# Moving work out of TensorE and VectorE in a fused Mamba, mixture-of-experts and attention kernel

**Profile.** The page is one execution under the profiler, slowest core; times in us unless marked ns, Lnnn a source line. Parts: engine busy times, 40 slices in busy tenths (PEclk is TensorE's granted clock), DMA queues, the critical chain, the costliest instruction groups (busy, mean ns, idle before and its releaser), DMA issues.

```text
span 656.8 us, 13047 instructions
## 1 busy us (share of the span) xinstructions
PE 601.8 (92%) x4536; PEld 557.0 (85%) x4536; DVE 519.5 (79%) x1164; ACT 384.1 (58%) x794; POOL 375.2 (57%) x321
## 2 busy tenths in 40 slices
PE   6479799879989999999999999899999999999998
PEld 5224588469889999999999999899989999999998
DVE  5599578977798889988998899879988896445454
ACT  5886545636658675777567755667476641515230
POOL 1097263559686597869686977597674765000000
PEclk9579699979989999999999999899999999999999
DMA  8733023103021211222030303030304000000000
GB/s 288 247 119 130 1 76 132 65 4 137 3 97 45 85 68 30 113 73 80 9 133 19 133 3 140 13 137 3 141 1 147 3 13 8 15 1 13 1 21 9
DMA packets 18163, 45.31 MB, mean 69 GB/s; under 512 B 2799, under 2 KB 13488, under 8 KB 13746
## 3 DMA queue, kind: packets, MB, share of 16 engines
q1 hardware_dynamic: 18098, 44.49, 19.3%
HBM read 40.02 MB, written 1.31 MB: 63 GB/s over the span
## 4 chain that ended last, share of the span: by engine, by line
PE 79%; DVE 9%; issue 4%; ACT 3%; POOL 3%; DMA 1%; SPq 1%; DVEq 0%; ACTq 0%; POOLq 0%
PE ps L1234 23%; PE ps L1062 15%; PE ps L1063 15%; PE ps L1064 15%; DVE st L925 3%; PE ps L1184 2%; PE ps L1283 2%; POOL st L479 2%; DVE ps L911 2%; DMA inner_ring<-gate_w 1%; PE ps L1120 1%; PE ps L1129 1%; PE ps L1296 1%; DVE X L1026 1%; PE ps L1274 1%
## 5 line engine op out<-in xcount | busy, mean ns | idle before, releaser
L479 POOL TENSOR_TENSOR st<-st,rows_ring 128x512 f32<-128x512 f32 x128 | 165.4, 1296 | 100.5 <-DVE st L925 100.5
L1234 PE MATMUL ps<-down,inner_ring 128*128 128x128 f32 (+1 forms) x1408 | 171.9, 275 | 0.0
L1234 PEld LDWEIGHTS ps<-down,inner_ring 128*128 128x128 f32 (+1 forms) x1408 | 165.8, 191 | 2.2 <-issue 1.4
L713 ACT ACTIVATE sg<-ps 128x512 f32<-128x512 f32 x176 | 104.6, 595 | 106.5 <-PE ps L1064 103.6
L1012 DVE TENSOR_TENSOR inner_ring<-sg,ps 128x512 f32<-128x512 f32 x176 | 118.8, 679 | 51.3 <-PE ps L1064 24.2
L925 DVE TENSOR_TENSOR_SCAN st<-dA,ps 128x512 f32<-128x512 f32 x128 | 155.2, 1214 | 5.1 <-ACT dA L668 2.6
L492 POOL TENSOR_TENSOR yacc<-yacc,st 128x512 f32<-128x512 f32 x96 | 123.1, 1282 | 5.7
L1062 PE MATMUL ps<-xhi,gate_hi 128*128 128x256 f32 x352 | 103.9, 295 | 17.6 <-DVE xlo L962 17.6
L668 ACT ACTIVATE dA<-delta,A 128x255 f32<-128x255 f32 x256 | 105.6, 494 | 1.8 <-POOL delta L471 1.7
L1062 PE MATMUL ps<-xhi,up_hi 128*128 128x256 f32 x352 | 105.3, 299 | 1.4 <-DVE inner_ring L1012 1.4
L1064 PE MATMUL ps<-xhi,gate_lo 128*128 128x256 f32 x352 | 101.2, 287 | 0.0
(11 more groups left out here) (150 smaller groups left out, 888.3 us busy)
## 6 DMA issues: line engine op xcount, KB each, us to landing
rows_ring<-bc SPq DMA_DIRECT2D x32, 1024.0 KB, 4.9
moved_rows<-inner_ring SPq DMA_DIRECT2D x96, 32.0 KB, 1.8
inner_ring<-gate_w SPq DMA_DIRECT2D x1, 1408.0 KB, 8.9
inner_ring<-up_w SPq DMA_DIRECT2D x1, 1408.0 KB, 11.2
down<-down_w SPq DMA_DIRECT2D x2, 512.0 KB, 8.9
out<-X SPq DMA_DIRECT2D x8, 128.0 KB, 1.8
X<-x SPq DMA_DIRECT2D x1, 896.0 KB, 6.0
down<-down_w SPq DMA_DIRECT2D x1, 384.0 KB, 8.3
```

The lines of the kernel that those rows point to most:

```text
L479: nc.gpsimd.tensor_tensor(st[:, i % NST], st[:, i % NST], row, ALU.mult).then_inc(s["m_p"], 1)
L713: nc.scalar.activation(sg[:, k % 2], two(bank_of(q, 2 * j)), ACT.Silu).then_inc(s["f_sg"], 1)
L1234: ins = nc.tensor.matmul(bank_of(q, 2 * NP + e)[:, c * H:(c + 1) * H], act_in, down[0:rows, e, n, :], start=n == 0, stop=n == NB - 1)
```

**Old kernel.**

| | before |
|---|---|
| time, median of 3 | 657.92 us (656.27 to 661.43) |
| profiled execution, own time | 658.64 us |
| its span | 656.8 us |
| busy: TensorE, VectorE, ScalarE, GpSimd | 92%, 79%, 58%, 57% |
| chain that ended last, share of TensorE | 79% |
| GpSimd product of a state with C (128x512) | 128 of 1296 ns |
| busy from 300 to 400 us: TensorE, VectorE, GpSimd | 96.2, 91.3, 77.5 us |

**Reference program.**

```python
x = x + mamba(layernorm(x), ...)      # 16 states, scan over 256 tokens, y = ... ; ssm @ out_w + out_b
x = x + ffn(layernorm(x), router_w, w_gate, w_up, w_down)
x = x + attn(layernorm(x), ...)       # einsum('bne,eh->bnh', u * attn_v, W_out) + b_out
x = x + ffn(layernorm(x), router_w, w_gate, w_up, w_down)

def ffn(x):
    logits = x @ router_w                       # 8 experts
    top_vals, top_idx = top_k(softmax(logits), 2)
    weights = top_vals / sum(top_vals)
    for e in range(8):
        w_e = sum(weights * (top_idx == e), axis=-1)
        out += w_e[:, None] * ((x @ w_up[e] * silu(x @ w_gate[e])) @ w_down[e])
```

**Change tried.** The loads of the fill are issued in another order: gate weights before the projection weights, sequence 1 apart and ahead of the up weights, sequences 2 to 7 later, in a step of their own. The remainders of the up weights (in four parts) and of the uv weights are computed on GpSimd. `out_b` and `b_out` are added to X on GpSimd, where the output projections had a product with a row of ones. The router's products go to one of 16 columns and one of 8 for each half of the tokens, and a reduction on VectorE adds the two halves of the 16 columns. The difference of the two top logits is formed on ScalarE, as the bias of the tanh; the weights are spread on GpSimd. The ring of states is four deep and that of decays eleven. The tables that set the order have other numbers throughout.

```diff
-NDA = 12
-NST = 3
+NDA = 11
+NST = 4
...
-TAPS = {"split_in": -14.04, "lo_in": 2.72, "split_rows": 43.71, "lo_rows": 46.83, "h_table": 3.55}
-WARM = {"m_turn": 8, "m_ph": 2, "m_xp": 16, "sum": 2, "out": 6}
-WEIGHTS = {"split_gate0": 17.8, "split_gate1": 17.85, "lo_gate0": 19.81, "lo_gate1": 22.15, "split_up0": 37.75,
-           "split_up1": 64.87, "split_uv": 75.62, "load_down": 90, "lo_up0": 143.91, "lo_up1": 148.91,
-           "lo_uv": 146.97}
+TAPS = {"split_in": 64.16, "lo_in": 64.9, "split_rows": 159.91, "lo_rows": 162.21, "h_table": 67.55}
+WARM = {"m_turn": 8, "m_ph": 2, "m_xp": 22, "sum": 2, "out": 6}
+WEIGHTS = {"split_gate0": 70.46, "split_gate1": 73.49, "lo_gate0": 74.36, "lo_gate1": 76.36, "split_up0": 82.09,
+           "split_up1": 84.33, "split_uv": 91.4, "load_x": 80.58, "load_down": 90, "lo_up0": 104.43,
+           "lo_up1": 113.81, "lo_uv": 160.34, "lo_up2": 118.86, "lo_up3": 123.42, "lo_rw": 100.12}
...
 @block.sync
-                for sem, dst, src in (("d_xpw", xpw[:], xproj_w), ("d_dtw", dtw[:], dt_w), ("d_outw", outw[:], out_w)):
-                    sp.dma_start(dst, src).then_inc(s[sem], 16)
+                sp.dma_start(gate_raw, gate_w).then_inc(s["d_gate"], 16)
+                sp.dma_start(xpw[:], xproj_w).then_inc(s["d_xpw"], 16)
+                sp.dma_start(dtw[:], dt_w).then_inc(s["d_dtw"], 16)
+                sp.dma_start(tiles(1, 1), seq(1, 1)).then_inc(s["d_x1"], 16)
+                sp.dma_start(up_raw, up_w).then_inc(s["d_up"], 16)
+                sp.dma_start(outw[:], out_w).then_inc(s["d_outw"], 16)
+                sp.dma_start(bias[:], bias_rows.rearrange("o (k h) -> (o k) h", k=2).partition_broadcast(P)).then_inc(s["d_bias"], 16)
...
-                sp.dma_start(tiles(1, S - 1), seq(1, S - 1)).then_inc(s["d_xs"], 16)
-                sp.dma_start(gate_raw, gate_w).then_inc(s["d_gate"], 16)
-                sp.dma_start(up_raw, up_w).then_inc(s["d_up"], 16)
...
+            def load_x(_):
+                sp.dma_start(tiles(2, S - 2), seq(2, S - 2)).then_inc(s["d_xs"], 16)
...
 @block.gpsimd
+            def split_up(k):
+
+                def part(_):
+                    pool.wait_ge(s["w_uh"], k // 2 + 1)
+                    cols = slice(k * HALF // 2, (k + 1) * HALF // 2)
+                    nc.gpsimd.tensor_tensor(up_lo[:, cols], up_raw[:, cols], up_hi[:, cols].bitcast(F32),
+                                            ALU.subtract).then_inc(s["w_ul"], 1)
+                return part
...
+            def m_bias(u):
+                if u == 0:
+                    pool.wait_ge(s["d_bias"], 16)
+                pool.wait_ge(s["m_xm"], u + 1)
+                nc.gpsimd.tensor_tensor(X[:, u], X[:, u], bias[:, 0:1, :].broadcast_to([P, NC, H]), ALU.add).then_inc(s["m_bs"], 1)
+
+            def a_bias(a):
+                pool.wait_ge(s["n_xm"], norms["a", a] + 1)
+                nc.gpsimd.tensor_tensor(X[:, a], X[:, a], bias[:, 1:2, :].broadcast_to([P, NC, H]), ALU.add).then_inc(s["a_bs"], 1)
+
+            def r_weight(q):
+                pool.wait_ge(s["r_w2"], q + 1)
+                pool.wait_ge(s["r_sp"], q + 1)
+                nc.gpsimd.tensor_tensor(spread_w[:], spread_w[:], each(w2[:]), ALU.mult).then_inc(s["r_pw"], 1)
+                pool.wait_ge(s["r_pw"], q + 1)
+                if q > 1:
+                    pool.wait_ge(s["f_x"], COMB * (q - 1))
+                nc.gpsimd.tensor_tensor(wts[:, q % 2], spread_w[:, :, 0], spread_w[:, :, 1], ALU.add).then_inc(s["r_w"], 1)
...
 @block.scalar
             def r_th(q):
                 table("silu")
-                act.wait_ge(s["r_dd"], q + 1)
-                nc.scalar.activation(dth[:], dd[:, :, 0], ACT.Tanh, scale=0.5).then_inc(s["r_th"], 1)
+                act.wait_ge(s["r_top"], NC * (q + 1))
+                nc.scalar.activation(half[:], top8[:, :, 1], ACT.Copy, scale=-0.5).then_inc(s["r_half"], 1)
+                act.wait_ge(s["r_half"], q + 1)
+                for c in range(NC):
+                    ins = nc.scalar.activation(dth[:, c:c + 1], top8[:, c, 0:1], ACT.Tanh, bias=half[:, c:c + 1], scale=0.5)
+                ins.then_inc(s["r_th"], 1)
...
 @block.vector
             def r_top(q):
                 dve.wait_ge(s["r_lg"], q + 1)
-                for c in range(NC):
-                    mark(nc.vector.max(top8[:, c, :], logits(c)))
+                mark(nc.vector.tensor_reduce(logit, parts, AX.X, ALU.add))
                 link()
                 if q:
                     dve.wait_ge(s["r_th"], q)
-                mark(nc.vector.tensor_tensor(dd[:], pairs(top8[:, :, 0:1]), pairs(top8[:, :, 1:2]), ALU.subtract))
+                for c in range(NC):
+                    nc.vector.max(top8[:, c, :], logits(c)).then_inc(s["r_top"], 1)
...
 @block.tensor
             def m_out(u):
...
-                nc.tensor.matmul(mambaps[:, 0:T], ones_rows[:], ob_rows, start=True, stop=False)
...
                 for c in range(NC):
                     cols = slice(c * P, (c + 1) * P)
-                    ins = three(chainps[:, T + c * NE:T + (c + 1) * NE], (xhi[q % 2][:, cols], xlo[q % 2][:, cols]),
-                                (rw_hi[:], rw_lo[:]))
+                    at = T + 2 * NE * c
+                    nc.tensor.matmul(chainps[:, at:at + 2 * NE], xhi[q % 2][:, cols], rw[:], start=True, stop=False)
+                    ins = nc.tensor.matmul(chainps[:, at:at + NE], xlo[q % 2][:, cols], rw_hi, start=False, stop=True)
                 ins.then_inc(s["r_lg"], 1)
...
             def a_wo(a):
...
-                nc.tensor.matmul(chainps[:, 0:T], ones_rows[:], wb_rows, start=True, stop=False)
```

More of the change, by code:

```diff
@@ L58 @@
- n_var n_rstd n_nb n_xm n_xt n_hi n_lo r_lg r_dd r_th r_w2 r_w
+ m_pg m_g m_dA m_dbx m_scan m_p m_ysum m_yacc m_yg m_out m_bs m_x1
+ n_var n_rstd n_nb n_xm n_xt n_hi n_lo r_lg r_top r_dd r_half r_th r_sp r_pw r_w2 r_w
  f_G f_U f_sg f_in f_dn f_x
- a_pb a_b a_qk a_pu a_u a_pv a_v a_sc a_rl a_sq a_av a_ua a_wo a_x
+ a_pb a_b a_qk a_pu a_u a_pv a_v a_sc a_rl a_sq a_av a_ua a_wo a_bs a_x
 """.split()
[L64 to L67, removed]
+AT = {"second": 34.79, "norm": -4.82, "norm2": -0.41, "route": 0.77, "pair": 1.666, "down": 19.36, "expert": 1.526,
+      "attend_norm": 0.93, "attend": 9.47, "attend_stretch": 1.443, "in": -145.26, "in_stretch": 1.709,
+      "soft": -118.73, "early": -85.96, "early_step": 1.105, "late": -51.93, "late_step": 1.79, "scan": -77.19,
+      "state": 4.201, "rows": 18.68, "dx": -5.96, "y0": -23.52, "m_out": -2.1, "m_gate": 3.17, "weights": -89.61}
@@ L103 @@
-PACE = {
[L104 to L107, removed]
@@ L108 @@
-STATE = {"dbx": -2.07, "scan": -0.33, "mulC": 1.21, "sum": 4.35}
+M_IN = {"m_stats": -1.8, "m_pow": -1.24, "m_nb": 0.04, "m_norm": 1.05, "m_turn": 1.91, "m_hi": 2.73, "m_lo": 3.92,
+        "m_ph": 4.37, "m_pad": 5.67, "m_tap0": 6.43, "m_mul1": 5.52, "m_add1": 6.47, "m_mul2": 8.31, "m_add2": 8.69,
+        "m_mul3": 8.7, "m_add3": 9, "m_h": 11.98, "m_xp": 13.65, "m_xe": 16.84, "bc_out": 21.3, "m_dt": 16.57,
+        "m_bias": 5.3}
+M_SOFT = {"m_abs": 6.93, "m_e": 8.21, "m_u": 9.08, "m_ln": 12.83, "m_v": 9.79, "m_pos": 12.61, "m_delta": 13.98}
@@ new lines @@
+M_GATE = {"m_pg": -2.52, "m_g": -2.09}
+M_OUT = {"m_gate": 3.41, "m_out": 4.96, "m_res": 6.76}
+NORM = {"n_stats": -0.39, "n_pow": 0.76, "n_nb": 2.24, "n_norm": 2.31, "n_turn": 4.14, "n_hi": 4.99, "n_lo": 4.53}
+ROUTE = {"r_logits": -0.14, "r_top": 0.73, "r_index": 0.99, "r_th": 1.85, "r_w2": 2.26, "r_spread": 1.85,
+         "r_weight": 2.57}
+ATTEND = {"a_pb": -0.48, "a_b": -0.86, "a_qk": 0.98, "a_pu": 0.63, "a_u": 1.44, "a_sc": 2.11, "a_rl": 3.31,
+          "a_sq": 4.81, "a_pv": 5.45, "a_v": 6.01, "a_av": 7.47, "a_ua": 9.31, "a_wo": 9.06, "a_x": 12.13,
+          "a_bias": 4.88}
@@ new lines @@
+PAIR = {"gate": -0.06, "up": 1.07, "silu": 1.1, "inner": 1.99}
+EXPERT = {"down": 1.13, "combine": 5.6}
+EARLY = {"f1": [-5.1, -0.8, -0.1, 0.1], "f2": [0.2, 0.2, 0.3, 0.7, 0.8, 0.1, 0.3, -0.2],
+         "scan": [6.6, -3.0, -1.8, -0.4], "state": [-0.092, 0.015, -0.007], "in": [-11.8, -1.3, -5.1, -1.2],
+         "soft": [-6.4, 7.2, 3.5, 1.0], "early": [19.0, -8.7, -6.8, 0.1], "late": [-17.8, 8.6, 2.4, 0.0],
+         "attend": [0.7, -2.0, -0.8, -2.5, -1.6, -1.5, -0.8, 1.5]}
+TAPS = {"split_in": 64.16, "lo_in": 64.9, "split_rows": 159.91, "lo_rows": 162.21, "h_table": 67.55}
@@ new lines @@
+WARM = {"m_turn": 8, "m_ph": 2, "m_xp": 22, "sum": 2, "out": 6}
+WEIGHTS = {"split_gate0": 70.46, "split_gate1": 73.49, "lo_gate0": 74.36, "lo_gate1": 76.36, "split_up0": 82.09,
+           "split_up1": 84.33, "split_uv": 91.4, "load_x": 80.58, "load_down": 90, "lo_up0": 104.43,
+           "lo_up1": 113.81, "lo_uv": 160.34, "lo_up2": 118.86, "lo_up3": 123.42, "lo_rw": 100.12}
+SHIFT = {"m_stats": [65.44, -4.56, 7.8], "m_pow": [67.3, -2.8, 6.4], "m_nb": [64.09, -6.36, 6.19],
+         "m_norm": [62.97, -7.93, 4.97], "m_turn": [62.4, -8.6, 6.5], "m_hi": [61.69, -9.41, 5.5],
```

(122 more changed lines are left out.)

55 lines of the change are left out of this document (8 added, 47 removed).

**Forecast.** TensorE was taken to bound the kernel from the first FFN pass on; 658 less 12 us for TensorE's removed products and 4 us for the fill gave 642 us, range 633 to 653.

**Outcome.** The edit saved 3.2% of the run time.

| | before | after |
|---|---|---|
| time, median | 657.17 us (656.27 to 661.43) | 637.07 us (635.95 to 638.38) |
| ratio, with its 95% interval | | 0.968 (0.964 to 0.972) |
| profiled execution, span | 656.8 us | 635.2 us |
| mean granted clock of TensorE | 0.961 | 0.983 |
| first scan of sequence 0 starts | 30.45 us | 26.7 us |

The kernel is 20 us faster. The starts of the passes tell where in the profiled executions: 9.5 us are won before the first pass, 13.4 us up to the third, and the rest comes slowly, up to 21.8 us.

What follows compares the result with a forecast made beforehand.

Steps and rivals of the forecast that it cites:

- 12 us were counted for TensorE's products: Router and output projections: two fewer router products per pass save about 8 us, bias products 6 us; 14 us, counted as 12.
- TensorE bounds the kernel from the first pass on, so its work counts nearly in full: From the first FFN pass, at 78 us: TensorE is 95 to 97% busy, so removed TensorE work shortens the kernel nearly in full.
- One product costs about 0.25 us: Router on TensorE: one 8-column product costs about 0.25 us; two fewer in each of 16 passes save about 8 us.
- The 8-column and the 16-column product cost the same: Router on TensorE: the 16-column product was taken to cost the same as an 8-column one, about 0.25 us.
- Moved behind the first chain, they bring the first scan forward by up to 7 us: Fill: gate-weight wait 3.1 us, gate split 1.36 us, up split 1.25 us and row split leave the chain before the first scan.
- I keep 4 us: Fill: of up to 7 us, 4 us kept, as GpSimd, 80 to 100% busy from 30 to 50 us, receives 7 us of up remainders.
- The way to the other side: GpSimd's added 2 us per sequence stall the scans, 8 us lost in fill; with worse fill order 668 us; slower: chance 0.07.

**Why the forecast held in the time and missed in its terms.**

The forecast was 642 us in a range of 633 to 653; 637.07 us were measured, 20 us under the 657.17 us of before. The direction and the range held. Of its two terms one was twice too large and one less than half of what the fill gave: 12 us were counted for TensorE's products, which gave 6, and 4 us for the fill, which gave 9.5, and 13.4 by the third pass. The two misses cancel, so that 642 us came this close is in part luck.

**What made the kernel faster.** The main cause is the new order of the steps in the fill and of the first two sequences, the second the products taken off TensorE. Undone one at a time in the changed kernel, the parts cost: with the order tables of before 8.6 us more (645.69 us), with the TensorE products put back 6.4 us (643.47 us), with the loads in the old order 2.4 us (639.45 us), with the remainders of up and uv on VectorE 1.5 us (638.52 us). They add up to 18.9 of the 20 us; parts undone singly need not add up, and the last two are little more than the scatter of the runs, though the first pass moves with both. All that the old order costs is there by the fourth pass, 8.3 us, up to 3.4 of it through a stretch of 6.8 us at half clock. Some of the whole gain is the clock, for which the forecast had no term: from the third pass on, the kernel before had two stretches of 3.4 us at half clock (from 183.8 and 422.8 us) and the changed kernel none before its last 1.3 us, up to 3.4 us. The kernel before also did the first 6.9 us of its first pass at half clock and the changed kernel did not; from the first to the second pass the distance between the two grew by 1.0 us. The ring of four states, the routing on GpSimd and the tanh bias on ScalarE were not tried by themselves.

**TensorE bounds the kernel from the first pass on, so its work counts nearly in full: this held in the main.** Priced by starts, as below, the removed products are 5.6 us. Putting them back cost 6.4 us, taking them out of the kernel before gave 5.9 us, and at equal clock about 5 and 4 us of these are left (estimates from the runs' granted clocks), most of the 5.6. TensorE stayed at 96% busy.

**"One product costs about 0.25 us": this is the step that failed.** The 12 us expected from TensorE were 6.4 us by putting the products back and 5.9 us by taking them out of the kernel before. The row's mean is the duration of one product, and neighbours overlap: router products of 0.25 us start 0.11 us apart, and a bias product of 0.36 us put the products behind it off by 0.13 us. Two router products and one bias product for each of 16 passes make 5.6 us by starts, where 14 us came out by durations. With 128 small products added to the changed kernel it took 24.2 us more (661.22 us). In its profiled execution, 22.1 us longer, the distance between starts was again 0.11 us, 14.2 us in all, and up to 8.5 us more were lost in five stretches of 3.4 us at half clock. The Trainium skill, TensorE: Matmul & The Clock Gate, section "Back-to-back issue gap", says that in a stream of weight loads and matmuls the spacing is set by both, pipelined, and gives some 81 ns at 128 columns. This trace agrees that neighbours overlap; its spacing is longer, 0.11 us at 8 and at 128 columns and 0.12 us at 256.

**The 8-column and the 16-column product cost the same: this held.** Six products took 0.59 us and four 0.37 us from the first start to the next group, one having 16 columns.

**"Moved behind the first chain, they bring the first scan forward by up to 7 us": only the row split was.** The gate splits still stand ahead of the first SiLU, 2.6 us of them in both kernels (the 1.36 us of the forecast is one of the two pieces). Their load is issued 2.4 us sooner, so that they run while VectorE does the convolution, and the SiLU starts at 13.2 in place of 16.1 us. The up split too stands ahead of the first scan, and now whole:

```profile
22.45 2.62 ACT L587 CAST up_hi<-inner_ring 128x1408 fp32r<-128x1408 f32 x2
...
26.70 1.22 DVE L965 TENSOR_TENSOR_SCAN st<-dA,ps 128x512 f32<-128x512 f32 x1 [0.53 <-ACT dA L711]
```

Before, half of it (1.36 us) stood there, with the row split (2.07 us on ScalarE, then 1.21 us on VectorE), which now comes at 79.4 us. The first scan came 3.7 us sooner, about half of the 7. With the loads in the old order it came at 29.1 us, 2.4 us later, with ScalarE waiting 2.75 us for the gate weights.

**"I keep 4 us" of the fill was mis-sized: it won 9.5 us.** Two things were missed. First, the 4 us won ahead of the scans were kept although GpSimd got the up remainders, 4 of 1.67 us as forecast, because the convolution of sequence 1 (3 products of 1.0 and 3 sums of 1.3 us) had left that stretch. Before, it lay between the scans of sequence 0, behind 19.65 us of idle time (GpSimd's timeline):

```profile
31.75 1.27 POOL L479 TENSOR_TENSOR st<-st,rows_ring 128x512 f32<-128x512 f32 x1 [19.65 <-DVE st L925]
32.98 1.04 POOL L450 TENSOR_TENSOR tap<-xpad,vec 128x512 f32<-128x512 f32 x1
```

After, it lies from 21 to 29 us, in that idle time, and the remainders took its place:

```profile
27.75 1.27 POOL L503 TENSOR_TENSOR conv<-conv,tap 128x512 f32<-128x512 f32 x1
...
36.54 1.68 POOL L443 TENSOR_TENSOR up_lo<-inner_ring,up_hi 128x704 fp32r<-128x704 f32 x1
```

Second, 5.3 us were won between the last scan of sequence 0 and the first pass, a stretch for which the forecast had no term. Before:

```profile
64.41 0.68 DVE L934 TENSOR_TENSOR yacc<-ps,gact 128x512 f32<-128x512 f32 x1
...
67.22 1.22 DVE L925 TENSOR_TENSOR_SCAN st<-dA,ps 128x512 f32<-128x512 f32 x1
68.35 0.40 DVE L938 TENSOR_TENSOR X<-X,ps 128x256 f32<-128x256 f32 x1
...
69.73 1.61 DVE L816 TENSOR_TENSOR up_lo<-inner_ring,up_hi 128x1408 fp32r<-128x1408 f32 x1
69.90 2.00 POOL L438 TENSOR_TENSOR n_r<-n_ve,neghalf 128x2 f32<-128x2 f32 x1
...
73.57 0.87 ACT L679 ACTIVATE n_xn<-X,n_b,n_r 128x128 f32<-128x128 f32 x2
...
77.44 0.42 DVE L962 TENSOR_TENSOR xlo<-ps,xhi 128x256 fp32r<-128x256 f32 x1 [2.12 <-ACT xhi L692]
```

and after:

```profile
59.88 0.69 DVE L974 TENSOR_TENSOR yacc<-ps,gact 128x512 f32<-128x512 f32 x1 [3.89 <-PE ps L1215]
...
61.88 0.42 DVE L979 TENSOR_TENSOR X<-X,ps 128x256 f32<-128x256 f32 x1
...
63.39 0.70 POOL L461 TENSOR_TENSOR n_r<-n_ve,neghalf 128x2 f32<-128x2 f32 x1 [5.55 <-DVE n_ve L991]
...
64.56 0.88 ACT L722 ACTIVATE n_xn<-X,n_b,n_r 128x128 f32<-128x128 f32 x2 [2.67 <-DVE n_b L996]
...
67.88 0.42 DVE L1003 TENSOR_TENSOR xlo<-ps,xhi 128x256 fp32r<-128x256 f32 x1 [1.71 <-ACT xhi L735]
```

From the gated sum (`yacc<-ps,gact`) to the first input of the pass (`xlo<-ps,xhi`) it is 13.0 us before and 8.0 us after. Before, the residual add X stood behind a scan of sequence 1, the power n_r on GpSimd took 2.0 us beside the remainder on VectorE, and the norm n_xn came behind gate and norm of later sequences. With the old order tables alone put back in the changed kernel, the same way took 12.0 us, the residual add came late again (66.0 us), and the router's first maximum was 4.9 us later.

**The way to the other side did not come.** GpSimd took the added work (24 us more busy time, 399.6 against 375.2 us) without stalling the scans: last scan of sequence 7 at 524.1 us in place of 544.4 us.

**What to carry to other kernels.**

Price a matmul that is to go by how far it puts off the start of the product behind it in the timeline, not by the mean duration of its row: here 0.11 against 0.25 us, and 0.13 against 0.36 us. Take the distance from the product in front to the one behind, less what is left of it without the product; its own start alone can mislead. In a fill with several engines, read the whole chain up to the first pass of the bounding engine, the steps behind the last scan too, and look for idle time of the engine that is to take work on: moving the convolution there is what made room. Where each engine's order is fixed, one step of a later item ahead of the step that is waited for can cost up to its full length: a scan of sequence 1 stood so ahead of the residual add, and an up remainder ahead of the power of the norm.

**What the runs showed of the hardware.**

A small operation of VectorE or GpSimd can take much longer beside a long one of the other. The power of 128x2 on GpSimd takes 0.70 us (median of 24) but took 2.00 us from 69.90 us, beside the 128x1408 remainder on VectorE from 69.73 to 71.34 us, and the same from 63.04 us beside the other remainder. In the changed kernel the reverse was seen: VectorE's 128x4 product, 0.16 us as a rule, took 0.64 us at 70.17 us and ended 0.02 us behind GpSimd's state product (69.51 to 70.79 us). The Trainium skill, GPSIMD Engine Reference, section "1. Specifications", names contention with VectorE instructions that have two SBUF inputs; both remainders are of that kind, and this trace agrees.

The granted clock fell to half (1.2 GHz) for 3.4 us at a time, often close to the router's small products. With eight more of them in each pass there were five such stretches that the changed kernel lacks, and each began within 0.6 us of the router's first maximum in its pass. The kernel before had two, from 183.8 and 422.8 us, with the router's maximum at 185.0 and 422.6 us; the changed kernel has neither. With the removed products put back both came again, from 174.0 and 412.9 us (router's maximum at 174.5 and 413.1 us); taken out of the kernel before, the second was gone. Each costs up to 1.7 us. Other stretches lie elsewhere: one of 6.8 us from 175.2 us with the old order tables, 3.9 us ahead of the router's maximum. Whether the small products bring them about was tried by their number alone, and a TensorE that waits about 1 us for the input of the pass just before is another candidate.
